# A change to a batched attention kernel: the transpose of A by VectorE in 32x32 blocks and DMAs inside SBUF

### What does this kernel compute?

```python
# layer 0, for each batch
u = gelu(cond @ W_proj + b_proj)
x = x + (u @ W_u) + x @ W_e                      # "rows of x1"
# layer 1, for each batch; X2 = x, X1 = cond spread over the rows
Q2, K2 = X2 @ Wq2 + bq2, X2 @ Wk2 + bk2
V = concat([X1, X2]) @ Wv + bv
A = softmax(Q2 @ K2.T / 16) - alpha * softmax(Q1 @ K1.T / 16)   # Q1, K1 constant over a batch's rows
out = x + A @ V
```

### What was edited?

Of the 32 batches, the first 30 no longer have A transposed by TensorE. ScalarE writes the normalised A with its columns cut into 32-wide pieces (`a_cut`), VectorE transposes 32x32 blocks of it in one instruction (`a_blocks`), and SyncE's queue starts sixteen DMAs per batch, each of 32 partitions by 512 bytes, that bring the blocks to the partitions of their keys (`a_keys`). ScalarE takes `a_h` from there instead of from PSUM, and GpSimd, no longer VectorE, makes `a_l`. A v of batch i is done two turns after the scores of i instead of one; the PSUM bank of `at_ps` becomes a fourth `o_ps`, and values now come before the x1 rows in a turn. Every engine's list is reordered to match. The last two batches are transposed by TensorE as before.

```diff
-    NX, NO, NP, NV = 4, 3, 3, 3
+    NX, NO, NP, NV = 4, 3, 4, 3
+    QB = P // 32
+    BY_DMA = B - 2
...
-        a_nat = sb("a_nat", [P, ST, S])
+        a_cut = sb("a_cut", [P, QB, DT, ST, 32])
+        a_blocks = sb("a_blocks", [P, 2, QB, DT * ST * 32])
+        a_keys = sb("a_keys", [P, 2, QB, DT, ST, 32])
+        a_nat = sb("a_nat", [P, 2, ST, S])
         a_h = sb("a_h", [P, 2, ST, S], F32R)
         a_l = sb("a_l", [P, 2, ST, S], F32R)
...
-        at_ps = ps("at_ps", [P, ST, S])
...
-        last_ps = (at_ps[:, 0, :], t_ps[:, 0, :])
+        last_ps = (s_ps[:, 0, :], t_ps[:, 0, :])
+
+        def keys_of(i):
+
+            return a_keys[:, i % 2].rearrange("p b k s j -> p (k s) b j")
...
-            for j in range(B - 1):
-                if j + NX < B:
-                    load(j + NX)
-                sp.wait_ge(o_done, j + 1)
-                sp.dma_start(out[j], o_sb[:, j % NO]).then_inc(o_stored[j % NO], 16)
+            def move_blocks(i):
+
+                n = i % 2
+                sp.wait_ge(blocks_done, i + 1)
+                if i >= 2:
+                    sp.wait_ge(al_done, i - 1)
+                for q in range(QB):
+                    for b in range(QB):
+                        sp.dma_start(a_keys[32 * q:32 * q + 32, n, b].rearrange("p k s j -> p (k s j)"),
+                                     a_blocks[32 * b:32 * b + 32, n, q, :]).then_inc(a_moved[n], 16)
+
+            def store_out(i):
+                sp.wait_ge(o_done, i + 1)
+                sp.dma_start(out[i], o_sb[:, i % NO]).then_inc(o_stored[i % NO], 16)
+
+            for i in range(B - 2):
+                if i + NX < B:
+                    load(i + NX)
+                if i >= 2:
+                    store_out(i - 2)
+                move_blocks(i)
+            for i in range(B - 4, B - 1):
+                store_out(i)
...
+            def a_low(i):
+                pool.wait_ge(ah_done, i + 1)
+                nc.gpsimd.tensor_tensor(a_l[:, i % 2].rearrange("p k (s b j) -> p (k s) b j", s=ST, b=QB), keys_of(i),
+                                        a_h[:, i % 2].bitcast(F32).rearrange("p k (s b j) -> p (k s) b j", s=ST, b=QB),
+                                        ALU.subtract).then_inc(al_done, 1)
...
+                if j >= 4:
+                    a_low(j - 4)
+            for i in range(B - 4, BY_DMA):
+                a_low(i)
...
                 pe.wait_ge(th_done, i + 1)
+                if i >= 1:
+                    pe.wait_ge(e_done, i)
...
             def transposes(i):
-                pe.wait_ge(al_done, i)
-                pe.wait_ge(a_done, i + 1)
+
+                pe.wait_ge(a_done, 1)
                 for k in range(ST):
                     for s in range(ST):
-                        last = nc.tensor.transpose(at_ps[:, k, s * P:(s + 1) * P], a_nat[:, s, k * P:(k + 1) * P], ident[:])
+                        last = nc.tensor.transpose(t_ps[:, k, s * P:(s + 1) * P], a_nat[:, 0, s, k * P:(k + 1) * P], ident[:])
                 last.then_inc(at_done, 1)
...
-            scores(0)
-            pe.wait_ge(x1l_done, 2)
-            queries(1)
-            pe.wait_ge(xs_done, 3)
-            rows_of_x1(2)
-            pe.wait_ge(vl_done, 1)
-            values(1)
-            transposes(0)
-
-            for i in range(1, B - 2):
+            for i in range(B - 2):
                 scores(i)
-                mix(i - 1)
+                if i >= 2:
+                    mix(i - 2)
                 pe.wait_ge(x1l_done, i + 2)
                 queries(i + 1)
+                pe.wait_ge(vl_done, i + 1)
+                pe.wait_ge(bias_done, i + 1)
+                values(i + 1)
                 pe.wait_ge(xs_done, i + 3)
-                pe.wait_ge(o_done, i)
+                if i == 1:
+                    pe.wait_ge(prep_sb["sums"], 1)
+                if i >= 2:
+                    pe.wait_ge(o_done, i - 1)
                 rows_of_x1(i + 2)
-                pe.wait_ge(vl_done, i + 1)
-                values(i + 1)
-                transposes(i)
 
             scores(B - 2)
             pe.wait_ge(x1l_done, B)
             queries(B - 1)
+            mix(B - 4)
             pe.wait_ge(vl_done, B - 1)
             pe.wait_ge(bias_done, B - 1)
             values(B - 1)
-            pe.wait_ge(e_done, B - 1)
             scores(B - 1)
             transposes(B - 2)
...
-                act.wait_ge(at_done, i + 1)
-                copy(a_h[:, i % 2], at_ps[:]).then_inc(ah_done, 1)
+                act.wait_ge(a_moved[i % 2], 16 * QB * QB * (i // 2 + 1))
+                copy(a_h[:, i % 2].rearrange("p k (s b j) -> p (k s) b j", s=ST, b=QB), keys_of(i)).then_inc(ah_done, 1)
...
             def normalise(i):
+
                 act.wait_ge(rden_done, i + 1)
+                if i >= 1:
+                    act.wait_ge(blocks_done, i)
                 for s in range(ST):
-                    last = activation(a_nat[:, s, :], e_nat[:, s, :], ACT.Identity, bias=neg_alpha_p1[:, i:i + 1],
-                                      scale=r_den[:, s:s + 1])
-                last.then_inc(a_done, 1)
+                    last = activation(a_cut[:, :, :, s, :].rearrange("p q k j -> p k q j"),
+                                      e_nat[:, s, :].rearrange("p (k q j) -> p k q j", k=DT, q=QB), ACT.Identity,
+                                      bias=neg_alpha_p1[:, i:i + 1], scale=r_den[:, s:s + 1])
+                last.then_inc(cut_done, 1)
...
-            exponent(0)
-            t_high(1)
-            act.wait_ge(prep_sb["p1_columns"], 1)
-            normalise(0)
-            x1_high(2)
-
-            for i in range(1, B - 1):
-                a_high(i - 1)
-                v_high(i)
+            for i in range(B - 2):
+                if i >= 1:
+                    x1_high(i + 1)
                 exponent(i)
+                if i == 0:
+                    act.wait_ge(prep_sb["p1_columns"], 1)
+                normalise(i)
                 t_high(i + 1)
-                normalise(i)
-                if i + 2 < B:
-                    x1_high(i + 2)
+                v_high(i + 1)
+                if i >= 1:
+                    a_high(i - 1)
+            x1_high(B - 1)
+            exponent(B - 2)
+            t_high(B - 1)
+            act.wait_ge(rden_done, B - 1)
+            for s in range(ST):
+                last = activation(a_nat[:, 0, s, :], e_nat[:, s, :], ACT.Identity, bias=neg_alpha_p1[:, B - 2:B - 1],
+                                  scale=r_den[:, s:s + 1])
+            last.then_inc(a_done, 1)
+            a_high(B - 3)
...
-            def a_low(i):
-                dve.wait_ge(ah_done, i + 1)
-                tt(a_l[:, i % 2], at_ps[:], a_h[:, i % 2].bitcast(F32), ALU.subtract).then_inc(al_done, 1)
+            def blocks(i):
+
+                dve.wait_ge(cut_done, i + 1)
+                if i >= 2:
+                    dve.wait_ge(a_moved[i % 2], 16 * QB * QB * (i // 2))
+                nc.vector.transpose(a_blocks[:, i % 2].rearrange("p q e -> p (q e)"),
+                                    a_cut[:].rearrange("p q k s j -> p (q k s j)")).then_inc(blocks_done, 1)
...
-            exponent_bias(0)
-            p1_columns()
-            v_low(0)
-            denominator(0)
-            t_low(1)
-            x1_low(2)
-
-            for i in range(1, B - 1):
-                a_low(i - 1)
-                if i == B - 2:
-                    v_low(i)
+            for i in range(B - 2):
+                if i >= 1:
+                    x1_low(i + 1)
+                else:
+                    v_low(0)
                 maximum(i)
                 exponent_bias(i)
+                if i == 0:
+                    p1_columns()
                 if i == 1:
                     rows()
                     dve.wait_ge(prep_sb["rowT"], 1)
-                if i < B - 2:
-                    output(i - 1)
-                    v_low(i)
+                if i >= 2:
+                    output(i - 2)
                 denominator(i)
+                blocks(i)
                 t_low(i + 1)
-                if i + 2 < B:
-                    x1_low(i + 2)
+                v_low(i + 1)
+            x1_low(B - 1)
+            maximum(B - 2)
...
```

More of the change, by code:

```diff
@@ L125, in build @@
         at_done, ah_done, al_done = sem("at_done"), sem("ah_done"), sem("al_done")
-        a2_done, ah2_done = sem("a2_done"), sem("ah2_done")
+        cut_done, blocks_done = sem("cut_done"), sem("blocks_done")
+        a_moved = [sem(f"a_moved{n}") for n in range(2)]
+        a2_done, ah2_done, al2_done = sem("a2_done"), sem("ah2_done"), sem("al2_done")
         av_done, o_done = sem("av_done"), sem("o_done")
@@ L134, in build @@
         u_ps = pieces(s_ps[:])[0]
-        r_ps, q1_ps, k1_ps, c_ps = pieces(at_ps[:])[:4]
-        sums_ps = at_ps[:].rearrange("p t n -> p (t n)")[:, 8 * B:9 * B + 1]
+        r_ps, q1_ps, k1_ps, c_ps = pieces(o_ps[:, NP - 1])[:4]
+        sums_ps = o_ps[:, NP - 1].rearrange("p t n -> p (t n)")[:, 8 * B:9 * B + 1]
```

(87 more changed lines are left out.)

### Where does the old version spend its time?

One profiled execution on the slowest core, in us unless ns is written; L12 is line 12 of the kernel. 1 busy time (PEld: TensorE's weight loads), 2 busy tenths in 40 slices (PEclk: granted clock), 3 DMA queues, 4 the chain that ended last, 5 costly groups with the idle time before them and its releaser, 6 DMA issues.

```text
span 265.5 us, 5408 instructions
## 1 busy us (share of the span) xinstructions
PE 258.3 (97%) x2123; PEld 255.9 (96%) x2123; DVE 166.3 (63%) x383; ACT 153.8 (58%) x395; POOL 84.5 (32%) x74
## 2 busy tenths in 40 slices
PE   6999999999999999999999999999999999999993
PEld 5999999999999999999999999999999999999992
DVE  0556766666767666667676666666766666667664
ACT  3343666656555666665556666665565666655570
POOL 2950334142333324043333332233333322330000
PEclk9999999999999999999999999999999999999999
DMA  7800022222211222222112222221022222210103
GB/s 234 325 2 0 0 84 79 81 79 78 80 42 43 79 81 79 83 80 77 48 39 79 81 79 79 81 77 52 33 83 79 79 81 81 79 40 4 38 2 120
DMA packets 11114, 19.53 MB, mean 74 GB/s; under 512 B 1617, under 2 KB 1873, under 8 KB 11089
## 3 DMA queue, kind: packets, MB, share of 16 engines
q1 hardware_dynamic: 10800, 19.14, 21.7%
q10 hardware_dynamic: 288, 0.04, 0.1%
HBM read 10.79 MB, written 8.39 MB: 72 GB/s over the span
## 4 chain that ended last, share of the span: by engine, by line
PE 92%; DVE 3%; ACT 2%; DMA 1%; issue 0%; DVEq 0%
PE o_ps L215 33%; PE v_ps L215 17%; PE s_ps L215 16%; PE t_ps L215 16%; PE at_ps L278 5%; PE at_ps L209 2%; DMA condT<-in_cond_columns 1%; PE s_ps L209 1%; ACT e_nat L431 1%; PE v_ps L329 1%; DVE neg_max L509 1%; DVE v_l L501 1%; PE v_ps L291 1%; DVE o_sb L528 0%; ACT a_nat L438 0%
## 5 line engine op out<-in xcount | busy, mean ns | idle before, releaser
L195 POOL TENSOR_TENSOR x_h<-x_col,zeros 128x512 fp32r<-128x512 f32 x32 | 41.7, 1303 | 147.7 <-DMA x_col<-in_x_columns 138.3
L431 ACT ACTIVATE e_nat<-s_ps,exp_bias 128x256 f32<-128x256 f32 x64 | 29.8, 471 | 52.8 <-DVE exp_bias L518 52.8
L495 DVE SCALAR_TENSOR_TENSOR t_l<-t_ps,h0T,t_h 128x256 fp32r<-128x256 f32 x64 | 28.0, 479 | 28.4 <-ACT t_h L417 28.3
L488 DVE SCALAR_TENSOR_TENSOR x_l<-o_ps,rT,x_h 128x256 fp32r<-128x256 f32 x64 | 28.1, 480 | 27.7 <-ACT x_h L411 27.7
L197 POOL TENSOR_TENSOR x_l<-x_col,x_h 128x512 fp32r<-128x512 f32 x32 | 41.5, 1296 | 2.5
L417 ACT ACTIVATE t_h<-t_ps,h0T 128x256 fp32r<-128x256 f32 x64 | 26.9, 472 | 16.0 <-PE t_ps L215 16.0
L438 ACT ACTIVATE a_nat<-e_nat,neg_alpha_p,r_den 128x256 f32<-128x256 f32 x62 | 33.7, 596 | 0.0
L426 ACT CAST a_h<-at_ps 128x512 fp32r<-128x512 f32 x31 | 18.2, 587 | 23.3 <-PE at_ps L278 23.3
L505 DVE TENSOR_TENSOR a_l<-at_ps,a_h 128x512 fp32r<-128x512 f32 x31 | 21.4, 692 | 13.8 <-ACT a_h L426 13.8
L411 ACT ACTIVATE x_h<-o_ps,rT 128x256 fp32r<-128x256 f32 x64 | 26.6, 470 | 4.1 <-PE o_ps L215 4.1
L215 PE MATMUL s_ps<-x_h,t_h 128*128 128x256 f32 x128 | 28.3, 303 | 0.1
(11 more groups left out here) (98 smaller groups left out, 544.8 us busy)
## 6 DMA issues: line engine op xcount, KB each, us to landing
x_col<-in_x_columns SPq DMA_DIRECT2D x32, 256.0 KB, 2.8
out<-o_sb SPq DMA_DIRECT2D x31, 256.0 KB, 2.0
wv_in<-in_wv_rows SPq DMA_DIRECT2D x2, 256.0 KB, 5.6
wk2T_in<-in_wk_columns SPq DMA_DIRECT2D x1, 257.0 KB, 4.8
wp_in<-in_wp_rows SPq DMA_DIRECT2D x1, 256.0 KB, 2.8
wu_in<-in_wu_rows SPq DMA_DIRECT2D x1, 256.0 KB, 3.2
we_in<-in_we_rows SPq DMA_DIRECT2D x1, 256.0 KB, 4.6
wq2T_in<-in_wq_columns SPq DMA_DIRECT2D x1, 256.0 KB, 5.0
```

The costliest lines, as they stand in the source:

```text
L195: nc.gpsimd.tensor_tensor(x_h[:, j % 2], x_col[:, j % NX], zeros[:], ALU.add).then_inc(xh_done, 1)
L431: last = activation(e_nat[:, s, :], s_ps[:, s, :], ACT.Exp, bias=exp_bias[:, s:s + 1], accum_out=den[:, s:s + 1])
L488: last = stt(out=x1_l[:, i % 2, t, :], in0=o_ps[:, i % NP, t, :], scalar=rT[:, t, i:i + 1], in1=x1_h[:, i % 2, t, :].bitcast(F32), op0=ALU ...
L495: last = stt(out=t_l[:, i % 2, e, :], in0=t_ps[:, e, :], scalar=h0T[:, e:e + 1], in1=t_h[:, i % 2, e, :].bitcast(F32), op0=ALU.add, op1=AL ...
```

### What were the times without the change?

| | |
|---|---|
| time, median of 3 (lowest, highest) | 266.99 us (266.92, 268.29) |
| the profiled execution's own time, and its span | 267.42 us, 265.5 us |
| TensorE busy, matmuls | 258.3 us (97%), 2123 |
| VectorE busy | 166.3 us (63%), 383 |
| ScalarE busy | 153.8 us (58%), 395 |
| GpSimd busy | 84.5 us (32%), 74 |
| TensorE's share of the chain that ended last | 92% |
| granted clock | 0.999 |
| mean of one x1 high half / x1 low half (128x256) | 470 ns / 480 ns |
| mean of one row maximum over 128x512 | 692 ns |

### What was expected?

SyncE's queue, or a two-turn loop through ScalarE, was to bound the kernel at about 7.75 us a turn, 0.18 us more than before: plus 5 us over 29 turns and 2 to 4 us for fill and drain, about 275 us (258 to 294).

### Faster or slower?

The kernel now needs 44.6% more time.

The kernel after the change takes 386.66 us (386.47 to 387.41, four runs) against 267.27 us before (four runs): the ratio is 1.446, 95% interval 1.442 to 1.451. The direction was forecast, the size was not, and the time lies far above the range.

The account below looks back on a forecast made before the run.

Parts of the forecast that it names:

- The direction: Whole kernel: slower predicted, with chance 0.67, against 0.27 for faster and 0.06 for no change.
- the range: Kernel time: 258 to 294 us around a predicted 275 us.
- Taking the transposes off TensorE gives a turn of 7.13 us and about 254 us if nothing else binds: TensorE: four transposes, 0.44 us a turn, leave in 30 batches; turn from 7.57 to 7.13 us, 13 us saved.
- SyncE's queue becomes the limit: SyncE's queue: sixteen moves, a load and a store need 7.6 us a turn, above TensorE's 7.13.
- About 0.42 us for each block move with its gap: SyncE's queue: estimated price of one 32-partition move, from starts of 0.34 to 0.44 us; no row covered only 32 partitions.
- The sum of the turn: SyncE's queue: 16 x 0.42 us for moves plus 0.87 us for a load and a store, 7.6 us.
- At 0.47 us a start the turn would be 8.4 us and the kernel near 292 us: SyncE's queue: the dearer case, each start at 0.47 us instead of about 0.42.
- The moves also close a loop over two turns through ScalarE, 7.7 us a turn: Moves 6.7 us, landing 2.0, a_high about 0.6, then x1 through blocks about 6.1: 15.4 us for two turns.
- the filling and draining of the pipe: Start and end of the kernel: 2 to 4 us more, from the pipe's longer delay.
- A start of 32 rows costs much less than one of 128: SyncE's queue, faster case: starts under about 0.3 us, TensorE bounds again, about 256 us; chance of faster 0.27.

### Why the direction was right and the size wrong

The main cause of the 387 us is the number of DMA starts on one queue, at a price above the forecast. Each of the sixteen moves per batch holds SyncE's queue for 0.59 us plus a gap of 0.04 us, so with the load and the store the queue needs 11.55 us a turn where TensorE needs 7.14. With the moves left out and all else kept, the kernel took 255.0 us; with half of them 255.4 us; with the same data taken through HBM in five starts instead of sixteen 253.5 us. With sixteen starts of the same shape that read HBM instead of SBUF, 0.46 us each with the gap, it took 307.9 us. So sixteen starts lose 41 us against the kernel before even at the lower price, and the higher price of a move inside SBUF adds another 79 us.

- "Taking the transposes off TensorE gives a turn of 7.13 us and about 254 us if nothing else binds": right. Without the moves the turn was 7.14 us and the time 255.0 us, 11.5 us under the kernel before; with five starts it was 13.0 us under it.
- "SyncE's queue becomes the limit": right, it is 83% of the chain that ended last.
- "About 0.42 us for each block move with its gap": this is the step that failed. Measured it is 0.63 us. A small part could have been read before. The kernel before shows loads directly behind one another in its timeline:

  ```profile
  1.18 0.42 SPq L157 DMA_DIRECT2D wu_in<-in_wu_rows  x1
  1.65 0.42 SPq L154 DMA_DIRECT2D x_col<-in_x_columns  x1
  2.11 0.43 SPq L159 DMA_DIRECT2D we_in<-in_we_rows  x1
  ```

  They start 0.47 us apart, so 0.42 was the length without the gap. The rest could not: each of those starts had one end in HBM, and no row of the kernel before showed a DMA from SBUF to SBUF. Moves of the same shape read from HBM took 0.42 us plus gap, moves inside SBUF of 128 partitions 0.60 us plus gap (one run each, 480 starts in each): it is the pair of memories, not the shape.
- The sum of the turn, redone: the forecast had 16 x 0.42 + 0.87 = 7.6 us for sixteen moves, a load and a store. Where no start is a long one, the sixteen took 10.0 instead of 6.7 us, which adds 3.3. The load and the store with their gaps took 1.2 instead of 0.87 us, which adds 0.3. Now and then a long start brings the sixteen to 10.35 us on average, which adds 0.35. 7.6 + 3.3 + 0.3 + 0.35 is the 11.55 us seen.
- "At 0.47 us a start the turn would be 8.4 us and the kernel near 292 us": the sum's form was right and its upper bound too low. Sixteen starts out of HBM, 0.46 us each with the gap, gave a turn of 8.81 us and 307.9 us. The long starts (0.4 us a turn) and the gaps around the load and the store make the turn longer than 8.4 us. Over 29 turns it is 29 x (8.81 - 7.57) = 36 us more than before, and about 5 us remain for the filling and draining of the pipe, where 2 to 4 were forecast.
- "The moves also close a loop over two turns through ScalarE, 7.7 us a turn": it was not what bound. From the start of a batch's last move to the blocks of the batch after next it took 161.45 - 153.07 = 8.4 us (8.7 was forecast), and those blocks then waited 5.4 us for the queue. With 10.35 us for the moves the loop would by itself allow a turn of (10.35 + 8.4) / 2 = 9.4 us. With half the moves or with five starts TensorE was busy for 199.5 or 199.6 of 200 us and bound the turn, not the loop, although with half the moves the loop ran close beside it.
- "A start of 32 rows costs much less than one of 128", the way to the faster side: wrong, 0.59 against 0.60 us inside SBUF.
- The range of 258 to 294 us took the spread of the rows seen for the spread of the unknown. A kind of transfer that no row covers, multiplied by 480, deserved a wider upper end. Even at the price of starts out of HBM the time, 307.9 us, lay above the range.

The granted clock fell from 0.999 to 0.88, and the same matmuls of A v took 358 instead of 282 ns on average. This is a consequence. TensorE now waits in every turn (80.6 us in all for `a_h`): from 141.4 to 144.2 us, for instance, it did nothing, and from 145 to 147 us its granted clock was 0.50 (1.2 GHz, the lower of its two levels), while from 158 to 163 us it was 1.00 (2.4 GHz). It holds only 6% of the chain, and with the moves left out the clock was 0.998 again.

In the Trainium skill, "DMA: Bandwidth & Descriptors", the table of the fixed costs of a DMA (section "Anatomy of one DMA — SWDGE (gpsimd) path") puts most of about 2 us on the wait for the write's receipt and only some 50 ns on the sequencer's dispatch; it is written for DMAs that GpSimd starts. On SyncE's queue here landing takes 1.8 us, close to that, but every start occupies the queue for 0.3 to 0.6 us, and where starts follow one another this sum is what counts. At 50 ns a start, the figure of that page, the sixteen would cost an estimated 0.8 us a turn; the measured 10.35 us decide.

### What carries over to other kernels?

Count DMA starts per turn and per queue as work of an engine, with a measured price by source and destination, before moving work to DMAs: here 16 x 0.63 us on one queue outweighed 0.44 us of TensorE by far. Whether a second engine's queue, taking half of the starts, would have saved the change was not run. Where a permutation needs many small pieces inside SBUF, one large store and a few strided loads through HBM can be cheaper than direct moves, if a few microseconds of latency are hidden by pipelining: 253.5 against 386.7 us here. A transpose of 0.44 us a turn on the bounding engine was worth its full 13 us once the replacement took five starts.

### What did the runs show of the hardware?

- A start of a DMA on SyncE's queue took 0.59 us (median) inside SBUF and 0.42 us out of HBM, at equal size and shape (16 KB, 32 partitions by 512 bytes). 128 partitions by 128 bytes took 0.60 us.
- A move inside SBUF also makes the start behind it longer: a 256 KB load directly behind the sixteen moves took 0.58 us, and 0.42 us behind moves out of HBM; the store behind that load took 0.43 us either way. But not all of the price lies there: the first move behind a store took 0.51 us, with half the moves even after a pause of 1.1 us, while a load out of HBM after a pause took 0.32 us (in the kernel with five starts) and an isolated store 0.32 to 0.34 us.
- In 14 of the 30 groups of sixteen starts one took 1.0 to 1.8 us. The same came with moves out of HBM, in 15 of 30 groups (0.9 to 1.6 us). Its cause was not tried and stays open, as does the reason why two ends in SBUF cost more.
- VectorE's 32x32 block transpose of 128x512 in 32 bits took 0.71 us, about what another pass of that size takes there (0.69 us).
